# Attention by tokens with four overlapping transposes, and another bank order for maxima and scores

**Profiler page.** One profiled execution on the slowest core, in us unless ns is written; L12 is line 12 of the kernel. 1 busy time (PEld: TensorE's weight loads), 2 busy tenths in 40 slices (PEclk: granted clock), 3 DMA queues, 4 the chain that ended last, 5 costly groups with the idle time before them and its releaser, 6 DMA issues.

```text
span 872.4 us, 21905 instructions
## 1 busy us (share of the span) xinstructions
PE 792.0 (91%) x6356; PEld 487.8 (56%) x6356; DVE 710.5 (81%) x1430; ACT 557.5 (64%) x1128; POOL 528.2 (61%) x684
## 2 busy tenths in 40 slices
PE   2688999999999999999999689999999899999994
PEld 1234555555555555555554557666666566666662
DVE  5576988898889989889987398888888888887885
ACT  1146887777778877877778346655555555556652
POOL 3446756656657667566533357666666676666664
PEclk9997999999999999999999799999999999999997
DMA  5634555555655655555420541444444544433430
GB/s 151 187 100 117 134 167 149 144 160 134 161 145 133 177 140 133 172 137 145 135 64 27 142 120 53 121 121 122 121 120 120 120 120 120 120 115 103 121 96 24
DMA packets 201643, 108.84 MB, mean 125 GB/s; under 512 B 10496, under 2 KB 201088, under 8 KB 201600
## 3 DMA queue, kind: packets, MB, share of 16 engines
q1 hardware_dynamic: 200048, 105.88, 45.0%
q10 hardware_dynamic: 1552, 2.44, 1.0%
HBM read 73.94 MB, written 33.82 MB: 124 GB/s over the span
## 4 chain that ended last, share of the span: by engine, by line
PE 50%; DVE 16%; issue 13%; POOL 9%; DMA 7%; ACT 2%; DVEq 1%; SPq 1%; POOLq 0%; ACTq 0%
PE bank L721 11%; DVE negmax L999 8%; PE bank L693 7%; PE bank L706 6%; DMA probs<-route_dram 6%; PE bank L823 4%; PE bank L728 3%; POOL place L507 3%; PE bank L729 3%; DVE k_stack L1073 3%; PE bank L730 3%; PE bank L803 2%; POOL rstd L516 2%; PE bank L887 2%; PE bank L783 2%
## 5 line engine op out<-in xcount | busy, mean ns | idle before, releaser
L999 DVE TENSOR_REDUCE negmax<-bank 128x2 f32<-128x512 f32 x512 | 321.3, 680 | 50.5 <-PE bank L706 46.3
L555 ACT ACTIVATE probs<-bank 128x512 f32<-128x512 f32 x512 | 292.2, 604 | 94.9 <-PE bank L693 93.9
L706 PE MATMUL bank<-k_stack,q_stack 48*128 48x256 bf16 x1024 | 168.9, 284 | 12.3 <-DVE negmax L999 5.4
L693 PE MATMUL bank<-q_stack,k_stack 50*128 50x256 bf16 x1024 | 168.1, 276 | 6.0 <-ACT probs L555 4.8
L728 PE MATMUL bank<-x_hi,hi_w 128*128 128x512 f32 x288 | 137.8, 479 | 11.3 <-DVE k_stack L1073 8.6
L721 PE MATMUL bank<-probs,v_aug 128*32 128x256 f32 x2048 | 138.8, 389 | 0.4 <-ACT attT L566 0.4
L693 PEld LDWEIGHTS bank<-q_stack,k_stack 50*128 50x128 bf16 x1024 | 75.5, 95 | 98.1 <-ACT probs L555 62.7
L1063 DVE TENSOR_TENSOR k_stack<-bank,probs 128x512 f32<-128x512 f32 x128 | 87.6, 685 | 44.4 <-DMA probs<-route_dram 26.2
L729 PE MATMUL bank<-x_hi,lo_w 128*128 128x512 f32 x288 | 115.4, 401 | 0.0
L730 PE MATMUL bank<-x_lo,hi_w 128*128 128x512 f32 x288 | 115.2, 400 | 0.0
L507 POOL TENSOR_TENSOR k_stack<-k_stack,probs 128x512 f32<-128x512 f32 x48 | 62.2, 1296 | 81.2 <-DVE k_stack L1073 73.4
(11 more groups left out here) (111 smaller groups left out, 1395.4 us busy)
## 6 DMA issues: line engine op xcount, KB each, us to landing
probs<-route_dram SPq DMA_DIRECT2D x128, 256.0 KB, 5.8
q_stack<-q_parts_dram SPq DMA_DIRECT2D x64, 192.0 KB, 3.2
k_stack<-k_parts_dram SPq DMA_DIRECT2D x64, 192.0 KB, 4.0
k_parts_dram<-k_parts SPq DMA_DIRECT2D x32, 192.0 KB, 2.0
q_parts_dram<-q_parts SPq DMA_DIRECT2D x32, 192.0 KB, 2.0
xT_sb<-xT SPq DMA_DIRECT2D x32, 128.0 KB, 2.1
k_parts_dram<-k_parts SPq DMA_DIRECT2D x32, 128.0 KB, 1.9
q_parts_dram<-q_parts SPq DMA_DIRECT2D x32, 128.0 KB, 2.0
```

What stands on the lines that cost most here:

```text
L555: nc.scalar.activation(probs[h][:], score_ps[BANK[h]][:].rearrange("p (j t) -> p j t", j=NT), ACT.Exp).then_inc(exp_done, 1)
L693: mm = pe.matmul(score_ps[BANK[h]][:, j * T:(j + 1) * T], k_stack[b.ring][first:last, h // 2, j * P:(j + 1) * P], q_stack[b.ring][first:la ...
L706: mm = pe.matmul(max_ps[BANK[h]][:, i * T:(i + 1) * T], q_stack[b.ring][first:last, h // 2, i * P:(i + 1) * P], k_stack[b.ring][first:last ...
L999: nc.vector.tensor_reduce(negmax[b.ring % 2][:, :, column], max_ps[BANK[h]][:].rearrange("p (i s) -> p i s", i=NT), AX_X, ALU.max, negate= ...
```

**Old kernel.**

| what | value |
|---|---|
| median of 3 runs | 873.24 us (871.66 to 875.74) |
| profiled execution, its own time | 874.22 us |
| span of that profile | 872.4 us, mean granted TensorE clock 0.982 |
| busy: TensorE, VectorE, ScalarE, GpSimd | 792.0, 710.5, 557.5, 528.2 us |
| the step by tokens (L823) in 60 to 460 us | 232 instructions, 8 per slot, starts from 79.0 to 451.2 us |

**Task.**

```python
qkv = (x @ W_qkv.T + b_qkv).reshape(B, T, H, 3 * hs)      # B=32, T=256, C=128, H=16, hs=8
q, k, v = qkv[..., :hs], qkv[..., hs:2*hs], qkv[..., 2*hs:]
att = jnp.einsum('bthd,bshd->bhts', q, k) / math.sqrt(hs)
att_prob = jax.nn.softmax(att, axis=-1)
att_v = jnp.einsum('bhts,bshd->bthd', att_prob, v).reshape(B, T, C)
x = _layernorm(x + att_v @ W_out.T + b_out)
# then x = _layernorm(x + experts(x))
```

**Patch.** The step by tokens was four f32 products of 128 rows with 72 columns picked from the identity. It is now four transposes with `used_first`, an identity whose columns are permuted so that the 72 used ones come first; each transpose writes 128 columns, and the next one starts 72 columns on and writes over the other 56. The gate's columns in the bank move out of the way. The heads of maxima and of scores get separate bank orders. Before, the bank of head 15 was last used 2 heads back, and that of head 1 as well; every other head was 3 or 4 back. Now the two short distances are at heads 6 and 8 for the maxima and at heads 12 and 14 for the scores.

```diff
+        used_first = sb("used_first", [P, P])
...
-        gate_ps = misc[:, 8 * NT * W:8 * NT * W + NT * E].rearrange("p (i e) -> p i e", i=NT)
+        gate_ps = misc[:, 3 * P - NT * E:3 * P].rearrange("p (i e) -> p i e", i=NT)
...
-        BANK = [h % 3 for h in range(H - 1)] + [1]
-        BACK = [next(d for d in range(1, H) if BANK[(h - d) % H] == BANK[h]) for h in range(H)]
+        def three_banks(twice):
+
+            order = [0, 1, 2] * (twice // 3) + [0, 1, 2, 1] + [0, 1, 2] * (4 - twice // 3)
+            return order, [next(d for d in range(1, H) if order[(h - d) % H] == order[h]) for h in range(H)]
+
+        MAX_BANK, MAX_BACK = three_banks(3)
+        EXP_BANK, EXP_BACK = three_banks(9)
...
+            columns = ident[:].rearrange("p (g w) -> p g w", w=32)
+            pool.tensor_copy(used_first[:, 0:4 * W].rearrange("p (g w) -> p g w", w=W), columns[:, :, 0:W]).then_inc(consts_set, 1)
+            pool.tensor_copy(used_first[:, 4 * W:P].rearrange("p (g w) -> p g w", g=4), columns[:, :, W:32]).then_inc(consts_set, 1)
...
-                if j == 0 and (b.later(1) or h >= BACK[h]):
-                    pe.wait_ge(exp_done, b.count(H, h + 1 - BACK[h]))
+                if j == 0 and (b.later(1) or h >= EXP_BACK[h]):
+                    pe.wait_ge(exp_done, b.count(H, h + 1 - EXP_BACK[h]))
...
-                if i == 0 and (b.later(1) or h >= BACK[h]):
-                    pe.wait_ge(max_red, b.count(H, h + 1 - BACK[h]))
+                if i == 0 and (b.later(1) or h >= MAX_BACK[h]):
+                    pe.wait_ge(max_red, b.count(H, h + 1 - MAX_BACK[h]))
...
-                        used = ident[:].rearrange("p (g w) -> p g w", w=32)[:, :, 0:W]
                         for i in range(NT):
                             for half in range(2):
-                                mm = pe.matmul(tok_ps[:, (2 * i + half) * 4 * W:(2 * i + half + 1) * 4 * W],
-                                               attT[:, half, i * P:(i + 1) * P], used, start=True, stop=True)
+                                first = (2 * i + half) * 4 * W
+                                mm = pe.transpose(misc[:, first:first + P], attT[:, half, i * P:(i + 1) * P], used_first[:])
```

More of the change, by code:

```diff
@@ L125, in attention_moe_layer @@
         tok_ps = misc[:, 0:8 * NT * W]
-        gate_ps = misc[:, 8 * NT * W:8 * NT * W + NT * E].rearrange("p (i e) -> p i e", i=NT)
+        gate_ps = misc[:, 3 * P - NT * E:3 * P].rearrange("p (i e) -> p i e", i=NT)
+        assert (2 * NT - 1) * 4 * W + P <= 3 * P - NT * E
         max_rows_ps = misc[0:2 * H, 3 * P:4 * P].bitcast(BF16)
@@ L554, in slot @@
                             act_e.wait_ge(av_mm, b.count(4, h // 4 - 3))
-                        nc.scalar.activation(probs[h][:], score_ps[BANK[h]][:].rearrange("p (j t) -> p j t", j=NT), ACT.Exp).then_inc(exp_done, 1)
+                        nc.scalar.activation(probs[h][:], score_ps[EXP_BANK[h]][:].rearrange("p (j t) -> p j t", j=NT), ACT.Exp).then_inc(exp_done, 1)
                     if not b.looped and b.c == B - 3 and h == ACT_ROUTE:
@@ L689, in shifted_scores @@
                         pe.wait_ge(c_in, 16 * 8)
-                if j == 0 and (b.later(1) or h >= BACK[h]):
-                    pe.wait_ge(exp_done, b.count(H, h + 1 - BACK[h]))
+                if j == 0 and (b.later(1) or h >= EXP_BACK[h]):
+                    pe.wait_ge(exp_done, b.count(H, h + 1 - EXP_BACK[h]))
                 first, last = HALF * (h % 2), HALF * (h % 2) + ROWS + 2
-                mm = pe.matmul(score_ps[BANK[h]][:, j * T:(j + 1) * T], k_stack[b.ring][first:last, h // 2, j * P:(j + 1) * P],
+                mm = pe.matmul(score_ps[EXP_BANK[h]][:, j * T:(j + 1) * T], k_stack[b.ring][first:last, h // 2, j * P:(j + 1) * P],
                                q_stack[b.ring][first:last, h // 2, :], start=True, stop=True)
@@ L701, in row_maxima_scores @@
                     pe.wait_ge(stack_in[b.ring], b.lap(64, 64))
-                if i == 0 and (b.later(1) or h >= BACK[h]):
-                    pe.wait_ge(max_red, b.count(H, h + 1 - BACK[h]))
+                if i == 0 and (b.later(1) or h >= MAX_BACK[h]):
+                    pe.wait_ge(max_red, b.count(H, h + 1 - MAX_BACK[h]))
                 other = 1 - h % 2
                 first, last = HALF * other, HALF * other + ROWS
-                mm = pe.matmul(max_ps[BANK[h]][:, i * T:(i + 1) * T], q_stack[b.ring][first:last, h // 2, i * P:(i + 1) * P],
+                mm = pe.matmul(max_ps[MAX_BANK[h]][:, i * T:(i + 1) * T], q_stack[b.ring][first:last, h // 2, i * P:(i + 1) * P],
                                k_stack[b.ring][first:last, h // 2, :], start=True, stop=True)
@@ L837, in slot @@
                         if b.c == 0 and not b.looped:
-                            pe.wait_ge(consts_set, 5)
+                            pe.wait_ge(consts_set, 7)
                         for i in range(NT):
@@ L998, in slot @@
                         column = PAIRS * (1 - h % 2) + h // 2
-                        nc.vector.tensor_reduce(negmax[b.ring % 2][:, :, column], max_ps[BANK[h]][:].rearrange("p (i s) -> p i s", i=NT),
+                        nc.vector.tensor_reduce(negmax[b.ring % 2][:, :, column], max_ps[MAX_BANK[h]][:].rearrange("p (i s) -> p i s", i=NT),
                                                 AX_X, ALU.max, negate=True).then_inc(max_red, 1)
```

**Predicted.** TensorE was taken to bound the attention stage: 0.4 us from transposes and 0.6 us from the last pair make 1.0 us a slot, counted as 0.7 over some 31 slots, 21 to 22 us, giving 852 us, range 841 to 864.

**After the run.** The kernel now needs 3.7% less time.

The kernel after takes 841.79 us (839.16 to 843.07, 4 runs) against 873.76 us (871.66 to 875.74, 4 runs): a ratio of 0.9631, 95% interval 0.9597 to 0.9664. That is 32.0 us less; 21.8 us had been forecast against the 873.8.

The account below looks back on a forecast made before the run.

Parts of the forecast that it names:

- The chain runs through TensorE almost without a break: Attention stage: TensorE bounds it; a slot's chain leaves it only near the last pair, 0.54 us issue and 0.68 us VectorE reduction.
- Four transposes are cheaper by about 0.4 us a slot: Step by tokens: four transposes cost 0.4 to 0.55 us against 0.88 us for the f32 products, all on the chain.
- The last pair loses some 0.6 us: Last pair of heads: moved short bank distances cut its 1.2 us, against about 0.55 us for a pair without waits.
- The sum on TensorE, 1.0 us a slot: Attention slot: both gains together take TensorE from 13.3 to 12.3 us.
- VectorE's 11.7 us plus its own waits leaves little room there, so I count 0.7 us: Attention slot: VectorE's work and waits were said to limit the 1.0 us gain on TensorE to 0.7 us.
- The time counted as slots alone: Whole kernel: 0.7 us over some 31 attention slots gives 21 to 22 us; the expert stage is untouched.
- The other side: Attention: new 0.6 us waits at heads 6 and 8, serialised transposes; slots grow 0.3 us, about 882 us; slower: 0.04.

**Why the prediction was right in direction and too small.**

It forecast 852 us, 841 to 864 us, and 841.8 us was measured, at the lower edge. The main cause is that the chain of work through a slot of the attention became 0.99 us shorter, 13.30 to 12.31 us: over the 31 distances between its 32 slots 29.2 us in the profiled runs. Two parts make it, and they add up. With the transposes alone the kernel took 860.4 us (13.05 us less) and a slot 0.49 us less, with the bank orders alone 854.7 us (18.7 less) and 0.50, with both 841.8 us (32.0 less) and 0.99.

- **The chain runs through TensorE almost without a break and leaves it only near the last pair of heads, for 0.54 us of issue and a reduction of 0.68: missed for most slots.** The prediction read one slot. Of the 19 slots of the kernel before that begin between 130 and 380 us, 4 look like it; in 15 the chain leaves TensorE at the end of the step by tokens and runs over VectorE for 3.4 us, up to the last pair. The sum came out all the same: VectorE begins that row of work when the step by tokens releases it, and with the transposes alone 16 of 20 slots still ran over VectorE while each slot lost 0.49 us. In the kernel after the chain does not leave TensorE in that stretch.
- **Four transposes are cheaper by about 0.4 us a slot, all on the chain: right.** The chain shows 1.04 us before and 0.59 after, 0.45; with them alone a slot lost 0.49 us. Four matmuls of 0.11 us put into the kernel after, behind the maxima of head 10, cost 0.43 us a slot and 12.3 us in all, so TensorE's time counts there too. By the Trainium skill, "TensorE: Matmul & The Clock Gate", section Terms, transpose mode is 4x faster for FP32. The trace points the same way with less: 1.04 us for 4 x 72 columns is 3.6 ns a column, 0.59 us for 4 x 128 is 1.15 ns, a factor of 3.1.
- **The last pair loses some 0.6 us by the moved short distances: the right wait, a little too large.** In the slot that the prediction read the pair takes 1.20 us, but most slots of the kernel before had 1.10: the mean of the steady part is 1.12 before and 0.58 after. The slot lost 0.50 us by the bank orders alone, and 0.51 by them on top of the transposes. The new places bring no wait of their own: from 130 to 380 us TensorE's weight path waited for the reductions for 5.5 us in all in the kernel before, and the kernel after shows no such wait.
- **The sum on TensorE, 1.0 us a slot: right, in part by luck.** The slots lost 0.99 us. The transposes had been counted too low, 0.4 for 0.49, and the pair too high, 0.6 for 0.50.
- **"VectorE's 11.7 us plus its own waits leaves little room there, so I count 0.7 us": this step failed.** VectorE's idle time before was room, not need. Its work per slot is 222.82 / 250 x 13.30 = 11.85 us before and 241.12 / 250 x 12.31 = 11.87 us after; its room was 1.45 us, the change used 0.99 of it and some 0.4 is left. Its waits were for TensorE, and shrank with TensorE's slot. With another 2.43 us of every 50 taken from VectorE, by reducing half of three heads' scores, the kernel took 841.5 us against 841.8, the same within the spread of the runs. The 31 distances between slots gave 29.2 us where 0.7 each makes 21.7: that is 7.5 us of what was missing.
- **The time counted as slots alone, with no term for the lead-in and the end: missed, by some 4 us.** In the profiled runs the lead-in became 1.9 us shorter, and the stretch behind the last start of the step by tokens 2.0. Without the discount the forecast would have been 31 us, near the 32.0 measured, but in part by luck: the last five distances gave 3.4 us together and not 5, and lead-in and end made up for it.
- **The other side, new waits at heads 6 and 8 and transposes made serial by writing over each other: did not come.** Four overlapping transposes take 0.59 us; the four in the same slot that write columns of their own take 0.37 + 0.22 us, the same.

One thing the prediction did not see: the last pair held two waits, one over the other. With the transposes and only the maxima's order moved a slot took 12.62 us, with only the scores' order 12.81, with neither 12.81, with both 12.31. The 0.68 us reduction on the chain named the longer wait; the wait for ScalarE's exponential, worth 12.62 - 12.31 = 0.31 of the 0.51 us, was hidden behind it. The Trainium skill, "Perfetto Trace Analysis", section Optimization Strategies, advises, when the matmul engine idles, to "optimize those engines that are blocking the critical path". Here VectorE was on that path in the kernel before, and its work per slot stayed at 11.9 us: the block went when TensorE stopped asking for the bank two heads after its last use in a place with nothing else to do.

The lead-in goes with the granted clock. From 60 to 80 us it was 0.74 in the kernel before and the two others with the scores' old order (the transposes alone, and the transposes with only the maxima's order moved), and their first step by tokens starts at 78.9 to 79.6 us; in the five with the new order it was 0.83 to 0.91, and that step starts at 74.6 to 77.1 us. At the lower of TensorE's two levels, 1.2 GHz, for part of these 20 us, the kernel before loses (1 - 0.74) x 20 = 5.2 us and the kernel after, at 0.83, 3.4 us, an estimate that takes TensorE to set the pace there; it makes 1.8 of the 1.9 us. The same estimate bears on the 5.1 us that the scores' order gave on top of the transposes without a shorter slot (855.3 against 860.4 us): 0.91 against 0.74 makes 3.4 us of the 3.5 by which the lead-in shrank. What stays open is why the clock is low for longer in some of these kernels; no run isolated it. The 2.0 us behind the last start are open too: over the eight kernels profiled that stretch takes 387.9 to 390.8 us, without an order that fits the edits.

**What to carry to other kernels.**

When a ring of banks does not divide the number of uses, its short distance has to stand somewhere: put it where the producer has other work between the two uses, and move it for every consumer of the pair at once, since a shorter wait hides behind a longer one. An engine that is busy for 89 or even 96% need not be the limit, though at 89% here it stood on the chain of most slots and held one wait: discount a gain only by the room that is left in a slot (slot length less busy time), and here 1.45 us of room held a gain of 1.0. Read more than one slot before you say where the chain runs. Here a product with an identity in f32 was worth replacing by transposes though these write columns that nobody needs.

**What the runs showed of the hardware.**

- Four f32 transposes of 128 columns, each writing over 56 columns of the one before in the same bank, hold the chain for 0.59 us, no longer than four that do not overlap.
- A 48x256 bf16 matmul that repeats the last one costs 0.11 us in a chain that is full, and four of them made a slot 0.43 us longer, with the granted clock at 1.00.
- The lead-in of 75 to 80 us differed by up to 5 us between kernels, and with it the granted clock from 60 to 80 us, 0.74 in the three longest and 0.83 to 0.91 in the others.
